# The causal mask of the first attention, added by GpSimd instead of VectorE

## The diff under test

The stage `mask` moves from VectorE's block to GpSimd's, with the same operands and the same semaphores; its eight tokens (`s0.0` to `s1.3`) leave VectorE's order and stand in GpSimd's, at the places shown. The order of the other stages on VectorE is as before; on GpSimd `nrm1.1` also moves ahead of `ln2_0.1` and `ln4_0.0`.

```diff
     "pool": """
-        tok0.0 tokln0.0 tok1.0 tokln1.0 tok0.1 tok1.1 tokln0.1 tokln1.1 nrm0.0 tok0.2 nrm1.0 ln2_1.0 ln2_0.0
-        ln3_0.0 nrm0.1 tok1.2 ln3_1.0 tokln1.2 tokln0.2 ln2_0.1 ln4_0.0 nrm1.1 ln4_1.0 ln2_1.1 tok0.3 ln3_0.1
-        nrm0.2 ln3_1.1 tok1.3 tokln1.3 tokln0.3 nrm1.2 ln4_1.1 ln4_0.1 ln2_0.2 nrm0.3 nrm1.3 ln2_1.2 ln2_0.3
...
+        tok0.0 tokln0.0 tok1.0 tokln1.0 tok0.1 tok1.1 tokln0.1 tokln1.1 s0.0 s1.0 nrm0.0 tok0.2 nrm1.0 ln2_1.0
+        ln2_0.0 s0.1 ln3_0.0 nrm0.1 s1.1 tok1.2 ln3_1.0 tokln1.2 tokln0.2 nrm1.1 ln2_0.1 ln4_0.0 ln4_1.0 s0.2
+        ln2_1.1 tok0.3 ln3_0.1 nrm0.2 ln3_1.1 tok1.3 tokln1.3 tokln0.3 s1.2 nrm1.2 ln4_1.1 ln4_0.1 s0.3 ln2_0.2
+        nrm0.3 s1.3 nrm1.3 ln2_1.2 ln2_0.3 ln3_0.2 ones.3 ln2_1.3 ln3_0.3 ln3_1.2 ln3_1.3 ln4_0.2 ln4_0.3
...
+            def mask(j):
+                def stage(i):
+                    ring1.read_out(pool, i, f"s{j}0", f"s{j}1")
+                    t = tanh_s[:, :, :, :].rearrange("p e c q -> p (e c) q")
+                    if i == 0:
+                        pool.wait_ge(ld["consts"], 16)
+                    nc.gpsimd.tensor_tensor(t, t, causal.unsqueeze(1).broadcast_to([P, H0, 32]),
+                                            ALU.add).then_inc(masked, 1)
+                return stage
...
-                         "nrm0": norm(0), "nrm1": norm(1), "ones": ones_b})
+                         "nrm0": norm(0), "nrm1": norm(1), "s0": mask(0), "s1": mask(1), "ones": ones_b})
...
-            def mask(j):
-                def stage(i):
-                    ring1.read_out(dve, i, f"s{j}0", f"s{j}1")
-                    t = tanh_s[:, :, :, :].rearrange("p e c q -> p (e c) q")
-                    if i == 0:
-                        dve.wait_ge(ld["consts"], 16)
-                    nc.vector.tensor_tensor(t, t, causal.unsqueeze(1).broadcast_to([P, H0, 32]),
-                                            ALU.add).then_inc(masked, 1)
-                return stage
...
-                    ("s", mask), ("den", den), ("fac", fac_), ("pT", probs_turned), ("out", out_))},
+                    ("den", den), ("fac", fac_), ("pT", probs_turned), ("out", out_))},
```

More of the change, by code:

```diff
@@ L97 @@
         split_b tokB1.1 st1_0.1 w0a tokC1.1 w1a split_qkv5 w0b w0c split_qkv2 st1_1.1 w0f w0g xT0.2 w1b w0h
[L98 to L121, removed]
@@ L122 @@
-        hc_1.2 hg_0.3 sb0_1.3 hf_1.2 sb1_1.3 hg_1.2 hh_0.3 hh_1.2 ha_1.3 hb_1.3 hc_1.3 down_0.2 hf_1.3 hg_1.3
-        hh_1.3 down_1.2 down_0.3 down_1.3""",
-    "pool": """
-        tok0.0 tokln0.0 tok1.0 tokln1.0 tok0.1 tok1.1 tokln0.1 tokln1.1 nrm0.0 tok0.2 nrm1.0 ln2_1.0 ln2_0.0
-        ln3_0.0 nrm0.1 tok1.2 ln3_1.0 tokln1.2 tokln0.2 ln2_0.1 ln4_0.0 nrm1.1 ln4_1.0 ln2_1.1 tok0.3 ln3_0.1
-        nrm0.2 ln3_1.1 tok1.3 tokln1.3 tokln0.3 nrm1.2 ln4_1.1 ln4_0.1 ln2_0.2 nrm0.3 nrm1.3 ln2_1.2 ln2_0.3
-        ln3_0.2 ones.3 ln2_1.3 ln3_0.3 ln3_1.2 ln3_1.3 ln4_0.2 ln4_0.3 ln4_1.2 ln4_1.3""",
+        ln1_0.1 w1c ln1_1.1 turn_gate1 den0.0 aT.1 fac0.0 tokA0.2 tokB0.2 pT0.0 w1f w2a w1g w2b xT1.2 w1h den1.0
@@ new lines @@
+        w2c fac1.0 pT1.0 turn_gate0 out0.0 w2f split_w1 w2g turn_up1 w2h turn_up0 out1.0 st2_1.0 st2_0.0 nT_0.0
+        nT_1.0 den0.1 h2_0.0 st3_0.0 fac0.1 ln3_0.0 pT0.1 tokA1.2 bT_0.0 h2_1.0 st3_1.0 tokB1.2 ln3_1.0
+        turn1_0.0 tokC1.2 bT_1.0 max1_0.0 tokC0.2 st1_1.2 st1_0.2 ln1_0.2 xT0.3 sub1_0.0 turn1_1.0 ln1_1.2
+        back1_0.0 aT.2 out0.1 den1_0.0 norm1_0.0 den1.1 max1_1.0 proj_0.0 fac1.1 st2_0.1 sub1_1.0 st4_0.0
+        back1_1.0 yn_0.0 ya_0.0 yb_0.0 yc_0.0 den1_1.0 norm1_1.0 pT1.1 yf_0.0 yg_0.0 yh_0.0 proj_1.0 yT_0.0
@@ new lines @@
+        st4_1.0 yn_1.0 ya_1.0 yb_1.0 sa0_0.0 yc_1.0 yf_1.0 yg_1.0 sa1_0.0 sb0_0.0 yh_1.0 sb1_0.0 ha_0.0 hb_0.0
+        yT_1.0 hc_0.0 hf_0.0 sa0_1.0 hg_0.0 hh_0.0 sb0_1.0 sa1_1.0 nT_0.1 sb1_1.0 ha_1.0 out1.1 hb_1.0 hc_1.0
+        st2_1.1 hf_1.0 nT_1.1 hg_1.0 down_0.0 hh_1.0 h2_0.1 tokA0.3 den0.2 st3_0.1 ln3_0.1 tokB0.3 down_1.0
+        xT1.3 fac0.2 bT_0.1 h2_1.1 st3_1.1 ln3_1.1 pT0.2 tokA1.3 turn1_0.1 tokB1.3 bT_1.1 tokC0.3 tokC1.3
+        st1_1.3 st1_0.3 turn1_1.1 den1.2 ln1_0.3 ln1_1.3 aT.3 max1_1.1 max1_0.1 sub1_1.1 back1_1.1 fac1.2
@@ new lines @@
+        sub1_0.1 back1_0.1 den1_1.1 den1_0.1 pT1.2 norm1_1.1 norm1_0.1 proj_1.1 st4_1.1 proj_0.1 st4_0.1 yn_0.1
+        ya_0.1 yb_0.1 yc_0.1 yn_1.1 ya_1.1 yb_1.1 yc_1.1 yf_0.1 yg_0.1 yf_1.1 yg_1.1 den0.3 yh_1.1 out0.2 yh_0.1
+        st2_0.2 yT_1.1 yT_0.1 fac0.3 sa0_1.1 sa0_0.1 sb0_0.1 sa1_0.1 sb1_0.1 pT0.3 ha_0.1 hb_0.1 den1.3 out1.2
+        fac1.3 hc_0.1 pT1.3 hf_0.1 nT_0.2 sb0_1.1 sa1_1.1 hg_0.1 sb1_1.1 st2_1.2 ha_1.1 hh_0.1 out0.3 hb_1.1
+        st2_0.3 hc_1.1 nT_1.2 nT_0.3 hf_1.1 hg_1.1 down_0.1 h2_0.2 st3_0.2 hh_1.1 ln3_0.2 bT_0.2 out1.3 st2_1.3
@@ new lines @@
+        h2_0.3 st3_0.3 ln3_0.3 turn1_0.2 nT_1.3 bT_0.3 down_1.1 max1_0.2 sub1_0.2 turn1_0.3 h2_1.2 st3_1.2
+        back1_0.2 ln3_1.2 max1_0.3 sub1_0.3 h2_1.3 bT_1.2 st3_1.3 den1_0.2 norm1_0.2 back1_0.3 turn1_1.2 ln3_1.3
+        proj_0.2 st4_0.2 den1_0.3 bT_1.3 norm1_0.3 yn_0.2 max1_1.2 ya_0.2 sub1_1.2 yb_0.2 yc_0.2 back1_1.2
+        yf_0.2 turn1_1.3 proj_0.3 yg_0.2 st4_0.3 den1_1.2 yh_0.2 norm1_1.2 yn_0.3 max1_1.3 ya_0.3 sub1_1.3
+        yT_0.2 yb_0.3 back1_1.3 proj_1.2 yc_0.3 st4_1.2 yf_0.3 den1_1.3 yg_0.3 yn_1.2 yh_0.3 ya_1.2 norm1_1.3
@@ new lines @@
+        yb_1.2 yc_1.2 sb1_0.2 yT_0.3 yf_1.2 sb0_0.2 yg_1.2 proj_1.3 yh_1.2 st4_1.3 ha_0.2 yT_1.2 yn_1.3 hb_0.2
+        ya_1.3 hc_0.2 sb0_0.3 sb1_0.3 yb_1.3 hf_0.2 yc_1.3 ha_0.3 yf_1.3 hb_0.3 sb1_1.2 yg_1.3 hc_0.3 yh_1.3
+        hg_0.2 sb0_1.2 yT_1.3 ha_1.2 hf_0.3 hb_1.2 hh_0.2 hc_1.2 hg_0.3 sb0_1.3 hf_1.2 sb1_1.3 hg_1.2 hh_0.3
+        hh_1.2 ha_1.3 hb_1.3 hc_1.3 down_0.2 hf_1.3 hg_1.3 hh_1.3 down_1.2 down_0.3 down_1.3""",
+    "pool": """
+        tok0.0 tokln0.0 tok1.0 tokln1.0 tok0.1 tok1.1 tokln0.1 tokln1.1 s0.0 s1.0 nrm0.0 tok0.2 nrm1.0 ln2_1.0
+        ln2_0.0 s0.1 ln3_0.0 nrm0.1 s1.1 tok1.2 ln3_1.0 tokln1.2 tokln0.2 nrm1.1 ln2_0.1 ln4_0.0 ln4_1.0 s0.2
+        ln2_1.1 tok0.3 ln3_0.1 nrm0.2 ln3_1.1 tok1.3 tokln1.3 tokln0.3 s1.2 nrm1.2 ln4_1.1 ln4_0.1 s0.3 ln2_0.2
+        nrm0.3 s1.3 nrm1.3 ln2_1.2 ln2_0.3 ln3_0.2 ones.3 ln2_1.3 ln3_0.3 ln3_1.2 ln3_1.3 ln4_0.2 ln4_0.3
+        ln4_1.2 ln4_1.3""",
```

## What the kernel has to compute

```
s = tanh(q . k / 8 / 50)          # softcap, ScalarE, 50 is put back as the scale of the exponential
s = s + causal                    # 0 where allowed, -100 where not
p = exp(50 * s)                   # ScalarE
p = p / sum(p) * gate             # VectorE makes the factor, GpSimd multiplies
out = p @ v                       # TensorE, after a transpose on VectorE
```

## Baseline

| | before |
|---|---|
| median of 2 runs | 306.78 us |
| the profiled execution: time / span | 309.68 us / 307.6 us |
| mean granted clock of TensorE | 0.983 |
| TensorE busy | 293.0 us (95%) |
| VectorE busy | 223.0 us (72%), 457 instructions |
| ScalarE busy | 126.1 us (41%) |
| GpSimd busy | 37.6 us (12%), 56 instructions |
| chain that ended last | PE 87%, DVE 6%, DMA 3%, issue 2% |

### Its profile

How to read it: one execution, slowest core, us unless ns; L and a number is a source line. 1 busy time by engine, 2 the same in 40 slices (tenths; PEclk the granted TensorE clock), 3 DMA queues, 4 the chain that set the end, 5 groups by cost and what they waited for, 6 DMA issues and landing times.

```text
span 307.6 us, 11258 instructions
## 1 busy us (share of the span) xinstructions
PE 293.0 (95%) x5078; PEld 262.9 (85%) x5078; DVE 223.0 (72%) x457; ACT 126.1 (41%) x270; POOL 37.6 (12%) x56
## 2 busy tenths in 40 slices
PE   6879999999999899999999999999999999995997
PEld 4669999999898799999898999798888777994985
DVE  5899989987475667568787326566954849999792
ACT  3564647465425323353324514342133323433331
POOL 1123012010131020000121101012211001100000
PEclk9999999999999999999999999999999979998799
DMA  7998022100000000000000000000000000000001
GB/s 243 370 320 293 4 72 71 70 2 2 4 2 2 4 3 2 2 4 0 17 21 3 5 4 2 4 2 2 2 17 2 20 4 2 4 2 0 0 20 51
DMA packets 8819, 12.77 MB, mean 42 GB/s; under 512 B 826, under 2 KB 5698, under 8 KB 8772
## 3 DMA queue, kind: packets, MB, share of 16 engines
q1 hardware_dynamic: 8772, 12.06, 12.0%
HBM read 11.01 MB, written 1.05 MB: 39 GB/s over the span
## 4 chain that ended last, share of the span: by engine, by line
PE 87%; DVE 6%; DMA 3%; issue 2%; SPq 1%; ACT 0%; DVEq 0%
PE psum L1258 80%; DMA ffw_raw<-in_L_ffn_aux_weight_dram 2%; PE psum L1569 2%; PE psum L1465 2%; PE psum L1354 1%; DVE qs L893 1%; PE psum L1329 1%; DMA cst<-in_consts_dram 1%; PE psum L1377 1%; SPq L506 1%; PE psum L1285 1%; DVE hha L1213 1%; PE psum L1546 0%; PE psum L1341 0%; DVE qs L871 0%
## 5 line engine op out<-in xcount | busy, mean ns | idle before, releaser
L581 POOL TENSOR_TENSOR ln_rs<-ln_mv,minus_half 128x1 f32<-128x1 f32 x40 | 27.1, 676 | 189.7 <-DVE ln_mv L951 189.6
L1258 PE MATMUL psum<-aT_hi,wqkv_hi 128*128 128x256 f32 x128 | 37.9, 296 | 0.0
L1258 PE MATMUL psum<-aT_lo,wqkv_hi 128*128 128x256 f32 x128 | 36.1, 282 | 0.0
L1258 PE MATMUL psum<-aT_hi,wqkv_lo 128*128 128x256 f32 x128 | 35.8, 280 | 0.0
L1258 PE MATMUL psum<-wout_s,oT 128*128 128x256 f32 x128 | 29.0, 379 | 0.0
L1258 PEld LDWEIGHTS psum<-wout_s,oT 128*128 128x128 f32 x128 | 23.9, 190 | 2.9
L605 ACT ACTIVATE qkT<-psum 128x512 f32<-128x512 f32 x32 | 18.6, 598 | 16.3 <-PE psum L1258 14.3
L1258 PEld LDWEIGHTS psum<-aT_hi,wqkv_hi 128*128 128x128 f32 x128 | 24.1, 188 | 0.6
L1258 PEld LDWEIGHTS psum<-aT_lo,wqkv_hi 128*128 128x128 f32 x128 | 24.1, 188 | 0.1
L1258 PEld LDWEIGHTS psum<-aT_hi,wqkv_lo 128*128 128x128 f32 x128 | 24.1, 188 | 0.0
L1258 PEld LDWEIGHTS psum<-probsT,v_s 32*64 32x64 f32 x1024 | 16.5, 133 | 3.5 <-issue 2.7
(11 more groups left out here) (220 smaller groups left out, 733.1 us busy)
## 6 DMA issues: line engine op xcount, KB each, us to landing
x_in<-in_x_dram SPq DMA_DIRECT2D x4, 512.0 KB, 6.2
wqkv_raw<-in_L_attn_w_qkv_dram SPq DMA_DIRECT2D x4, 512.0 KB, 7.0
wout_s<-in_L_attn_w_out_dram SPq DMA_DIRECT2D x4, 256.0 KB, 2.7
out_dram<-res SPq DMA_DIRECT2D x8, 128.0 KB, 1.7
wqkv_raw<-in_L_attn_w_qkv_dram SPq DMA_DIRECT2D x1, 768.0 KB, 8.0
w_raw<-in_L_attn_W_qkv_dram SPq DMA_DIRECT2D x1, 768.0 KB, 12.4
wdn_raw<-in_L_ffn_w_down_dram SPq DMA_DIRECT2D x1, 704.0 KB, 9.6
tokw_raw<-in_L_tok_W_dram SPq DMA_DIRECT2D x1, 512.0 KB, 4.1
```

What stands on the lines that cost most here:

```text
L581: nc.gpsimd.tensor_tensor(ln_rs[:, s, k, j:j + 1], ln_mv[:, s, k, j, 1:2], minus_half[:, :], ALU.pow).then_inc(rstd_ready[f"{k}_{j}"], 1)
L1258: return nc.tensor.matmul(o_, a, b, start=first, stop=last)
```

## On the chip

Slower: a run takes 0.63% more time than it did.

The changed kernel takes 310.87 us (median of 33 runs, 308.19 to 313.18); the kernel before takes 309.0 us (median of 32 runs, 306.22 to 311.74). The ratio is 1.0063 with a 95% interval of 1.0041 to 1.0086: slower by 1.3 to 2.7 us. The spread of 5 us in the changed kernel goes with the granted clock of TensorE (its share of full speed): its runs took 313.0 us on average at a mean granted clock of 0.978 and 308.8 us at 0.994.

A forecast was written before the change was run, and what follows sets the result against it. TensorE was taken to bound the kernel where the change acts. From 306.8 us, perhaps 0.5 us of idle TensorE won back and 0.3 us lost gave about 306.6 us, with a range of 304.4 to 308.9 us.

The forecast's parts named there:

- TensorE bounds the kernel there: In the stretches holding the eight mask additions, TensorE is idle for only 1.8 us of 171 us together.
- at most 1.8 us of TensorE's idle time to win: Stretches with the masks: most a shorter VectorE queue could win back, with little of it standing behind the mask.
- 5.5 us leave VectorE and 8.4 us come to GpSimd: Eight mask additions of 0.69 us leave VectorE; at 1.05 us each on GpSimd, its idle time holds them.
- the step from tanh to exponential grows by 0.36 us a mask: Link from tanh to exponential: each use grows by 0.36 us with the mask on GpSimd.
- the exponential's wait of 3.5 us for a mask in VectorE's queue mostly goes: In two uses the exponential waited 3.5 us for a mask behind long VectorE work; that should mostly go.
- none of it is on the path that sets the end: Longer link and shorter wait at the exponential: neither sets the end, as TensorE has other matmuls between scores and mixing.
- 0.3 us might be lost where a later mask or a VectorE slower beside GpSimd shows through: Loss term of the sum: 0.3 us for a later mask or slower VectorE beside GpSimd.
- The gain of 0.5 us: Gain term of the sum: perhaps 0.5 us of idle TensorE won back.
- The strongest slower way: GpSimd's order puts masks before reciprocal square roots and normalisation; all eight show on TensorE: 315.2 us; slower by over 2%: 0.04.
- The level: Time of the kernel before from which the forecast started, 306.8 us.

## Afterwards

### Why the prediction was wrong

The forecast was no change, 306.6 us in a range up to 308.9. The kernel became slower by 0.63% (0.41% to 0.86%), 310.87 us against 309.0.

**The main cause** is the place of one mask, that of tile 1 in pass 2, in GpSimd's queue. It stands there behind two reciprocal roots of layer norms that wait for late statistics. The mask thus started 0.79 us after the last statistics started, where VectorE had started it 0.12 us after them, and it takes 1.29 us against 0.68. ScalarE's exponential waited for it, ScalarE's next copy stood behind the exponential, and TensorE, which needed that copy, came 1.05 us later. With this mask moved ahead of the two roots, and all eight still on GpSimd, TensorE's delay at this place was 0 (2.67 us between two of its matmuls on either side, 2.68 before the change, 3.73 after it). With the masks of tile 0 in passes 0 and 1 and this one put back on VectorE it was 0 as well, and with those three alone on GpSimd it was 1.03 us.

**The second cause** is GpSimd's mask of tile 0 in pass 1, which ran beside two normalisations on VectorE. They took 1.36 us in place of 0.73, and TensorE came 0.42 us later. In each of the three kernels that have this mask on GpSimd, two of TensorE's instructions around the place stand 1.55 us apart, and in both that have it on VectorE 1.13 us. This mask too stands behind two roots in GpSimd's queue; another place for it was not tried.

Together the two make 1.47 us, inside the measured 1.3 to 2.7. The rest, about 0.5 us in the middle, is not settled. One comparison of traces showed a further 0.41 us after the first mask; a kernel with that mask on GpSimd in the same place did not have it, so it is not charged to the change. It is one of the pauses of TensorE that end shortly after a load of 16 KB of instructions. In single traces these took 3.1 us in the kernel before, 3.5 us in the changed one and up to 5.6 us in the kernels with some or all masks on GpSimd; that spread is wider than the rest that is open.

The steps one by one:

- That TensorE bounds the kernel there, and that a shorter queue on VectorE has at most 1.8 us of TensorE's idle time to win: this held. Nothing was won; the idle time in the stretches that hold the masks rose to 3.2 us.
- That 5.5 us leave VectorE and 8.4 us come to GpSimd: VectorE's busy time fell by 3.3 us only and GpSimd's rose by 11.2. Beside masks on GpSimd three other operations of VectorE took 0.97, 0.63 and 1.07 us longer than before, and one mask took 2.52 us on GpSimd.
- That the step from tanh to exponential grows by 0.36 us a mask: too small. The price was taken from GpSimd's multiplication of the same shape, 1.05 us; the mask took 1.29 us, so the step grew by 0.60 us.
- That the exponential's wait of 3.5 us for a mask in VectorE's queue mostly goes: it rose to 4.6 us. GpSimd's queue at that place waits for the same statistics of VectorE, and adds its own roots.
- That none of it is on the path that sets the end, since TensorE has other matmuls: this is the step that failed. It looked at what TensorE does between the scores and the mixing of the first attention. The path went another way, through ScalarE's queue: the copy that stands behind the exponential serves the second attention of an earlier pass, and TensorE lost 1.05 us there.
- That 0.3 us might be lost where a later mask or a VectorE slower beside GpSimd shows through: right in kind on both, too small. The later mask cost 1.05 us and the slower VectorE 0.42, 1.47 us in place of 0.3. The gain of 0.5 us that was set against it did not come.
- The strongest slower way, in which GpSimd's order puts each mask in front of the roots and all eight masks of 1.05 us show on TensorE, 8.4 us: not what happened. At the place that cost 1.05 us the mask stood behind the roots, not in front of them. With only the five masks that are not at one of the places above left on GpSimd, the profile put no wait of TensorE down to them, and the kernel took 1.0024 (0.9986 to 1.0062) of the time before; fitted at a like granted clock (an estimate) it was 0.6 us below the kernel before.
- The level was off as well, and it is what carries the time out of the range. The kernel before was taken at 306.78 us, from two runs; over 32 runs its median is 309.0 us, and over 29 later ones 311.35 us. With the measured loss of about 1.9 us, 306.78 us would have become 308.7 us, just inside the range. The profiled execution of the kernel before, at 309.68 us, was a sign of that, and the range of 304.4 to 308.9 us was built on the lower number.

### What to carry to other kernels

An operation that moves to an idle engine joins that engine's order: look at what stands in front of it there and what that waits for, and follow the consumer's queue on to whatever stands behind it. A busy share of 12% says nothing on either. Before a range is set around a median of two runs, look at how far another execution of the same kernel lies from it.

### What the runs showed of the hardware

Some operations of GpSimd and VectorE did not run side by side: the later one ended only after the earlier had. In the changed kernel, VectorE's long operation with two operands in SBUF and GpSimd's first mask:

```profile
45.21 1.75 DVE L886 SCALAR_TENSOR_TENSOR wgu_raw<-wgu_raw,wq_s 128x1536 f32<-128x1536 f32 x1
...
45.58 2.52 POOL L591 TENSOR_TENSOR tanh_s<-tanh_s,cst 128x512 f32<-128x512 f32 x1 [5.72 <-ACT tanh_s L718]
```

The mask began 1.38 us before VectorE's operation ended at 46.96 us and took 2.52 us. It thus ended 1.14 us after VectorE's, a little sooner than the 1.29 us of a mask alone: some 0.15 us of it (an estimate from these rows) had passed before it was held. The kernel before shows the other order, GpSimd first, with the mask still on VectorE at 1.54 us in place of 0.69:

```profile
87.46 1.54 DVE L1030 TENSOR_TENSOR tanh_s<-tanh_s,cst 128x512 f32<-128x512 f32 x1
...
87.30 1.15 POOL L590 TENSOR_TENSOR probs<-probs,fac 128x512 f32<-128x512 f32 x1 [0.45 <-DVE fac L1048]
```

Not every operation of VectorE is held: a transpose of 128x512 took its usual 0.71 us beside a mask of 1.28 us.

```profile
89.33 1.28 POOL L591 TENSOR_TENSOR tanh_s<-tanh_s,cst 128x512 f32<-128x512 f32 x1
...
89.40 0.71 DVE L1058 STREAM_TRANSPOSE probsT<-probs 128x512 f32<-128x512 f32 x1 [0.94 <-POOL probs L600]
```

The Trainium skill, in "SBUF — State Buffer", section "Who interferes with whom", says that a VectorE instruction with two inputs in SBUF contends with a GpSimd instruction that reads SBUF, that one in a two-port mode, which a tensor-scalar operation can enter, contends with GpSimd too, and that whichever is first has the shared ports for its whole length while the other stands. The traces agree: GpSimd's mask took 1.23 us more beside the first kind, and the two normalisations, which are tensor-scalar operations, took 0.63 us more beside a mask. That an operation with one input outside those modes is left alone, as the same section has it, agrees with the transpose's 0.71 us.

TensorE's streams of small matmuls have pauses that go with the loading of instructions. In five traces all 26 pauses for which the profile names no releaser, 0.2 to 1.6 us long, end 1.2 to 1.6 us after a packet of 16 KB of instructions has ended; at one and the same place the pause was 1.06 us in the kernel before and 1.33 us in the changed one. A difference of some tenths of a microsecond between two single traces can be that alone.
